# Two transformer stacks around a memory scan: attention output computed transposed, probabilities normalised on GpSimd

## Chip, cores and metric

The kernel runs on the 8 cores of one Trainium2 chip. Each core computes one of the 8 sequences by itself (256 tokens of 128 features); the cores exchange nothing. The metric is the device time of the slowest core in microseconds (us).

## The reference, cut

```python
def stack(x):                                   # DEPTH = 6 layers
    for i in range(6):
        x = attn_layer(shift_tokens(x), Wqkv[i], qs[i], ks[i], Wo[i]) + x
        x = ffn_layer(shift_tokens(x), ...) + x
    return x
# attn_layer: 16 heads of 64; q, k = l2norm(.) * scale, rotary; windows of 32 that look one window back
#   sim = q k^T * 8, masked;  attn = softmax(sim);  out = attn v;  out @ Wo
# ffn_layer: layer norm, (a, gate) = xn @ W1 + b1,  a * gelu(gate) @ W2 + b2
x = x + 0.5 * stack(layernorm(x))
x = x + memory_scan(layernorm(x))               # 256 sequential steps
x = x + 0.5 * stack(layernorm(x))
```

All in float32.

## The kernel before, in words

It is written by hand: every engine has one program in order, and semaphores join them. x stands with features on partitions and tokens in columns. Each stack has 12 *streams*: 6 layers times two halves of 128 tokens. A stack is a loop over 14 *slots*. In slot n three streams are at work: p = n+1 is projected (q, k, v, rotary, norms, turns), a = n has its attention, output product and residual, and f = n-1 its FFN, which ends in the new xs. The first slot of a stack has only p, the second a and p, the last but one a and f, the last f; ten have all three. Heads come in two groups u = 0, 1 of 8 heads (4 pairs c of 2 heads e), 512 columns each. Between the stacks the memory scan runs; nothing of the change lies in it.

What happens in a slot, by line:

- **Projection.** `project(p, i)` fills bank_p[i % 2], i = 0..5 being q0, k0, v0, q1, k1, v1 (PE, L864). ACT squares q and k (`fill`, L1066) or copies v to v_rows (L1059). DVE's `rotate(p, n)` (n = q0, k0, q1, k1) makes two products (L1212, L1216) once the square is done, and only after both may the bank be filled again. `square_sums` (L1224), `clamp` (L1228), `norms` on ACT (L1071, L1074). POOL's `turn` adds the products (L1372) and `norm_keys` (L1378) scales k. PE's `transpose_qk` (L879) turns the four tiles and ACT's `qk_out` (L1089) copies them. SP writes v_rows to v by 16 DMAs (`place_values`, L802).
- **Attention.** `scores(a, u)` (PE, L888, L896) fills bank_s; DVE takes maxima (L1235) and subtracts them (L1241); POOL multiplies with the norm of q (`scale_scores`, L1366); ACT `exps` (L1095); DVE `prob_sums` (L1246 sum, L1248 reciprocal); PE `probs_T` turns the probabilities into bank_t or bank_m (L909), ACT `probs_out` copies them (L1100); `attend(a, u)` (L926) multiplies with v into bank_o[e]; DVE `out_norm` (L1257) multiplies the output by the reciprocal sums; PE `out_T` (L935) turns it and ACT `out_out` (L1105) copies it to oT. `out_product(a)` (L945), DVE `residual` (L1266, L1267, tile fs), `means` (L956), ACT `ffn_square` (L1110) and `ffn_deviation` (L1114 Ln, L1117 Exp), then a table load.
- **FFN of f.** DVE `normalize` (L1273 fm, L1278 fn), PE `hidden` (L965, L968) into bank_o, ACT gelus (L1124), a table load, DVE `gate` (L1285), PE `ffn_out` (L975), DVE's xs (L1297, L1299), which the next projection waits for.

Every float32 product appears as two LDWEIGHTS and two MATMUL records (a turn as one each). The order within each queue is written out in loops over the slots; the diff shows it. In slots without a projection `keep_clock` issues spare matmuls (L294). SP loads the next layer's weights at the start of even slots (`load_projection`, L778, L780) and its output and FFN weights in odd ones (L786 to L790). `layer_tables` (L1358) on POOL builds the rotary table of a layer from its scales, once per layer.

Of the kernel before, what the change touches and what calls it, by code (L numbers as in the profile page):

```python
# [101 lines left out]
def build(nc, xT, w_qkv, w_o, w_1, w_2, smalls, scales, mem_w, consts, out, stacks=STACKS):  # L102
    ctx = ExitStack()
    with ctx:
# [63 lines left out]
        o = act_sb("o", [128, GROUPS, GROUP])  # L168
# [78 lines left out]
        s_full, pt_full, o_full, ot_full, f_full = sem("s_full"), sem("pt_full"), sem("o_full"), sem("ot_full"), sem("f_full")  # L247
# [7 lines left out]
        max_done, diff_done, sum_done, rsum_done, o_done = sem("max_done"), sem("diff_done"), sem("sum_done"), sem("rsum_done"), sem("o_done")  # L255
# [514 lines left out]
        def _(sp):  # L770
# [3 lines left out]
            def load_projection(layer):  # L774

                p = layer % 2
                wait(sp, proj_full, count(6, HALVES * (layer - 2) + 1, 5))
                sp.dma_start(wqkv[:, p, :], w_qkv[layer % LAYERS]).then_inc(wqkv_in[p], 16)  # L778
                wait(sp, rots_done, layer - 1)
                sp.dma_start(scale_in[:, p, :, :], scales[layer % LAYERS]).then_inc(scale_at[p], 16)  # L780
# [48 lines left out]
        def _(pe):  # L829
# [52 lines left out]
            def scores(s, u):  # L882

                _, p, j = place(s)
                pe.wait_ge(qk_done, count(4, s, 2 * u + 1))
                wait(pe, diff_done, count(2, s, u - 1))
                for e in range(2):
                    pe.matmul(bank_s[e][:, 0:256], identb[:, :], mask[:, j, :], start=True, stop=False, skip_group_check=True)  # L888
                for c in range(GROUP_PAIRS):
# [10 lines left out]
                last.then_inc(s_full, 1)  # L900
# [11 lines left out]
            def attend(s, u):  # L912
# [65 lines left out]
            for stack in range(stacks):  # L978
# [9 lines left out]
                for slot in slots(stack):  # L988
# [6 lines left out]
                    if a is not None:  # L995
                        scores(a, 1)
# [28 lines left out]
                    if a is not None:  # L1025
                        out_product(a)
# [414 lines left out]
```

## Time and profile before

| | |
|---|---|
| median of 3 runs | 920.28 us (919.47 to 923.63) |
| the profiled execution, its own time | 918.92 us |
| its span (first to last instruction, slowest core) | 917.1 us |
| spans of the 8 cores | 913.2 to 917.1 us |
| stack 1 / scan / stack 2 in the span | about 0 to 293 / 293 to 625 / 625 to 917 us |
| mean granted TensorE clock | 0.81 of full speed (1.00 in the stacks' slots, about 0.5 in the scan) |

The profiled execution's rows are of core 0, the slowest. Busy time is the time in which an engine executes; instructions of one engine overlap a little in the rows, as their durations include the pipeline's latency. A start time minus the start before it on the same engine is what an instruction occupies.

### The profile page before, as it was taken

What the parts mean: (1) busy time and instruction counts of PE and PEld (TensorE: products, weight loads), DVE (VectorE), ACT (ScalarE), POOL (GpSimd) and SP (SyncE); (2) the same over time, 40 slices, a digit from 0 to 9 for tenths busy, and PEclk for the clock granted to TensorE, in tenths of its full rate; (3) what the DMA queues carried; (4) which work ended last, traced back from release to release, by engine and by line L of the source; (5) the groups of instructions that cost most, each with busy time, mean ns of one, the idle gap of its engine ahead of it and who ended that gap; (6) DMA issues with size and microseconds to landing.
All of it is one profiled execution on the core that took longest, in us unless ns stands there. A gap on an engine that the chain in (4) does not pass through costs nothing.

```text
span 917.1 us, 24675 instructions; the slowest of 8 cores (913.2 to 917.1 us)
## 1 busy us (share of the span) xinstructions
PE 757.2 (83%) x9226; PEld 523.2 (57%) x9226; DVE 661.4 (72%) x2343; ACT 477.4 (52%) x1209; POOL 343.4 (37%) x592
## 2 busy tenths in 40 slices
PE   4888888888888668878788888877788888888887
PEld 1466655656667445556555655554455666566566
DVE  3677677677773888888878887884677776767774
ACT  2466666666663224444444444443466666666664
POOL 2444444444442642232223222222444444444440
PEclk9799999999999755555555555556799999999999
DMA  8414261525260000000000000000425152515230
GB/s 246 113 43 124 50 173 46 169 52 162 69 187 3 1 0 1 1 1 0 1 1 0 1 1 1 1 1 0 131 47 171 46 172 50 171 46 171 52 85 8
DMA packets 41855, 59.59 MB, mean 65 GB/s; under 512 B 8588, under 2 KB 27016, under 8 KB 40200
## 3 DMA queue, kind: packets, MB, share of 16 engines
q1 hardware_dynamic: 41736, 58.01, 23.0%
q8 instruction: 73, 1.20, 0.5%
q14 instruction: 46, 0.38, 0.1%
HBM read 34.26 MB, written 0.13 MB: 38 GB/s over the span
## 4 chain that ended last, share of the span: by engine, by line
DVE 26%; issue 16%; PE 12%; ACT 7%; POOL 6%; POOLq 0%; DVEq 0%; ACTq 0%
DVE poly L495 5%; PE bank_o L605 4%; DVE cap L499 4%; DVE res L528 3%; ACT root L626 3%; POOL diff L1366 3%; DVE prod L1216 3%; DVE bank_o L488 2%; PE bank_s L571 2%; PE bank_p L571 2%; DVE ssq L1224 2%; PE bank_p L864 1%; POOL turned L1378 1%; DVE prod L1212 1%; DVE fac L499 1%
## 5 line engine op out<-in xcount | busy, mean ns | idle before, releaser
L605 PE MATMUL bank_o<-terms,ones 128*128 128x40 f32 x512 | 162.8, 424 | 58.9 <-POOL terms L712 43.8
L605 PEld LDWEIGHTS bank_o<-terms,ones 128*128 128x128 f32 x512 | 127.4, 313 | 113.6 <-POOL terms L712 82.8
L864 PE MATMUL bank_p<-wqkv,xs 128*128 128x512 f32 x288 | 154.0, 645 | 26.9 <-DVE prod L1216 18.6
L1372 POOL TENSOR_TENSOR turned<-prod 128x512 f32<-128x512 f32 x96 | 121.3, 1274 | 75.5 <-DVE prod L1216 75.5
L712 POOL TENSOR_TENSOR terms<-fac 128x20 f32<-128x20 f32 x254 | 56.9, 224 | 192.5 <-DVE fac L499 191.3
L633 ACT ACTIVATE w_rows<-cap,res 128x20 f32<-128x20 f32 x256 | 80.0, 313 | 83.3 <-DVE cap L499 74.1
L1366 POOL TENSOR_TENSOR diff<-diff,rnorm 128x512 f32<-128x512 f32 x48 | 50.1, 1044 | 150.8 <-DVE diff L1241 150.8
L864 PEld LDWEIGHTS bank_p<-wqkv,xs 128*128 128x128 f32 x288 | 48.3, 194 | 89.4 <-DVE prod L1216 52.3
L626 ACT ACTIVATE root<-res 128x1 f32<-128x1 f32 x256 | 51.9, 203 | 88.2 <-DVE res L528 88.2
L1212 DVE TENSOR_TENSOR prod<-bank_p,rots 128x512 f32<-128x512 f32 x96 | 65.8, 685 | 33.3 <-ACT sq L1066 32.9
L1378 POOL TENSOR_TENSOR turned<-turned,rnorm 128x512 f32<-128x512 f32 x48 | 50.1, 1044 | 75.1 <-ACT rnorm L1074 75.1
L499 DVE SCALAR_TENSOR_TENSOR cap<-res,root 128x1 f32<-128x1 f32 x255 | 56.4, 221 | 23.3 <-ACT root L626 0.3
L1066 ACT ACTIVATE sq<-bank_p 128x512 f32<-128x512 f32 x96 | 55.8, 590 | 22.1 <-PE bank_p L864 20.5
L495 DVE TENSOR_TENSOR_SCAN poly<-w_rows,bank_o 128x40 f32<-128x40 f32 x256 | 60.5, 236 | 8.8
L1216 DVE TENSOR_TENSOR prod<-bank_p,rots 128x512 f32<-128x512 f32 x96 | 65.4, 681 | 0.0
L879 PE MATMUL bank_p<-const,turned 128*128 128x128 f32 x384 | 56.3, 279 | 10.0 <-DVE prod L1216 6.5
L1059 ACT ACTIVATE v_rows<-bank_p 128x512 f32<-128x512 f32 x48 | 28.7, 597 | 68.0 <-PE bank_p L864 68.0
L1224 DVE TENSOR_REDUCE ssq<-sq 128x8 f32<-128x512 f32 x96 | 62.7, 676 | 0.0
L879 PEld LDWEIGHTS bank_p<-const,turned 128*128 128x128 f32 x384 | 43.4, 142 | 18.2 <-DVE prod L1216 13.5
L1095 ACT ACTIVATE prob<-diff 128x512 f32<-128x512 f32 x48 | 30.2, 630 | 43.5 <-POOL diff L1366 43.3
L528 DVE TENSOR_TENSOR_SCAN res<-w_rows,poly 128x10 f32<-128x10 f32 x256 | 46.0, 180 | 7.7
L488 DVE TENSOR_TENSOR bank_o<-res,carry 128x4 f32<-128x4 f32 x256 | 42.3, 165 | 12.6 <-PE bank_o L605 10.7
(229 smaller groups left out, 1421.7 us busy)
## 6 DMA issues: line engine op xcount, KB each, us to landing
v<-v_rows SPq DMA_DIRECT2D x360, 64.0 KB
wqkv<-in_w_qkv SPq DMA_DIRECT2D x12, 1536.0 KB, 9.3
wo<-in_w_o SPq DMA_DIRECT2D x12, 512.0 KB, 5.4
w<-in_w SPq DMA_DIRECT2D x12, 341.0 KB
scale_in<-in_scales SPq DMA_DIRECT2D x12, 128.0 KB, 9.2
w<-in_w SPq DMA_DIRECT2D x12, 128.0 KB
const<-in_consts SPq DMA_DIRECT2D x1, 706.0 KB, 6.4
w<-in_w SPq DMA_DIRECT2D x12, 42.5 KB
```

Source lines behind the costliest of these rows:

```text
L495: dve.tensor_tensor_scan(g.poly[:, t % 2, :], w_row, bank_o[t % 2][:, 0:ROW], 0.0, ALU.mult, ALU.add).then_inc(scan_ready, 1)
L499: return dve.scalar_tensor_tensor(out=out, in0=in0, scalar=scalar, in1=in1, op0=op0, op1=op1)
L605: pe.matmul(bank_o[t % 2][:, 0:ROW], g.ones[:, :], g.terms[:, t, :], start=True, stop=True).then_inc(coef_full, 1)
L626: act.activation(g.root[:, t % 4:t % 4 + 1], now[:, TAU_AT:TAU_AT + 1], ACT.Sqrt).then_inc(root_done, 1)
L633: act.activation(g.w_rows[:, t % (2 * STEPS), :].rearrange("p (a b) -> p a b", b=SLOTS)[:, :, 1:3], g.cap[:, 0:1].unsqueeze(2).to_broadcas ...
L864: pe.matmul(bank_p[i % 2][:, :], xs[:, HALF * j:HALF * j + HALF], wqkv[:, p, at:at + GROUP], start=True, stop=True).then_inc(proj_full, 1)
L879: last = pe.transpose(bank_p[n % 2][:, 128 * c:128 * c + 128], turned[:, n, 128 * c:128 * c + 128], ident)
L1212: dve.tensor_tensor(prod[:, n % 2, 0, :].rearrange("p (h d) -> p h d", d=HEAD_DIM), bank, c_table, ALU.mult).then_inc(prod_done, 1)
L1216: dve.tensor_tensor(prod[:, n % 2, 1, :].rearrange("p (h r d) -> p h r d", h=GROUP_HEADS, r=2), swapped, s_table, ALU.mult)\
L1224: dve.tensor_reduce(ssq[:, u, kind, :], sq[:, n % 2, :].rearrange("p (h d) -> p h d", d=HEAD_DIM), AX.X, ALU.add).then_inc(ssq_done, 1)
L1366: pool.tensor_tensor(d, d, rnorm[:, s % 2, u, 0, :].unsqueeze(2).to_broadcast([128, GROUP_HEADS, 64]), ALU.mult).then_inc(scaled_done, 1)
L1372: pool.tensor_tensor(turned[:, n, :], prod[:, n % 2, 0, :], prod[:, n % 2, 1, :], ALU.add).then_inc(turned_done, 1)
```

## The change

The change concerns the stacks alone.

1. `out_norm` and the tile o are gone. POOL's new `norm_probs(a, u)` multiplies the probabilities by the reciprocal sums before they are turned. probs_T waits for it (semaphore normed).
2. `attend` swaps its operands: v (64x64) is loaded as weights and probT (64x32) streams, so the result comes out with head features on partitions, in bank_o[u], rows by e. `out_T` is gone, and out_out copies bank_o[u] straight to oT. attend(a, 1) no longer waits for out_norm.
3. `scores(a, 1)` is issued in halves around ffn_out; the maxima have a function of their own.
4. The order changes on PE (output product ahead of all turns of q and k, means between them), ACT (squares of q0 and k0 ahead of exps(a, 1); norms(p, 1) ahead of the q, k copies), DVE (ffn_out and prob_sums(a, 0) ahead of the second maxima), POOL and SP (scales before wqkv; a layer's table is built at the end of the slot before).

```diff
             def probs_T(s, u):
-                pe.wait_ge(prob_done, count(2, s, u))
-                wait(pe, ot_done, count(2, s - 1, u))
+                pe.wait_ge(normed, count(2, s, u))
+                wait(pe, pt_done, count(2, s - 1, u))
...
-                if u:
-                    pe.wait_ge(o_done, count(2, s, 0))
-                else:
+                if u == 0:
                     wait(pe, hid_done, count(3, s - 1, 2))
+                    wait(pe, ot_done, count(2, s - 1, 1))
...
-                            last = pe.matmul(bank_o[e][32 * g:32 * g + 32, 64 * c:64 * c + HEAD_DIM],
-                                             probT[rows, u, 128 * c + 32 * g:128 * c + 32 * g + 32],
-                                             v[rows, p, HALF_WINDOWS * j + g, d0:d0 + HEAD_DIM], start=True, stop=True)
+                            at = 128 * c + 32 * g
+                            last = pe.matmul(bank_o[u][rows, at:at + 32], v[rows, p, HALF_WINDOWS * j + g, d0:d0 + HEAD_DIM],
+                                             probT[rows, u, at:at + 32], start=True, stop=True)
...
+            def norm_probs(s, u):
+                pool.wait_ge(rsum_done, count(2, s, u))
+                pr = prob[:, u, :].rearrange("p (h k) -> p h k", k=64)
+                pool.tensor_tensor(pr, pr, rsum[:, u, :].unsqueeze(2).to_broadcast([128, GROUP_HEADS, 64]), ALU.mult).then_inc(normed, 1)
```

The orders of one slot, before and after (the conditions left out; p, a, f are the streams):

```
PE before:  scores a0 | hidden f | scores a1 | ffn_out f | probs_T a0 | project 0,1 | probs_T a1 | attend a0
            | project 2,3,4 | attend a1 | out_T a0 | project 5 | out_T a1 | transpose_qk 0,1 | out_product a
            | transpose_qk 2 | means a0 | transpose_qk 3 | means a1
PE after:   scores a0 | hidden f | scores a1 first half | ffn_out f | scores a1 second half | project 0,1
            | probs_T a0 | project 2,3 | attend a0 | probs_T a1 | project 4 | attend a1 | project 5
            | out_product a | transpose_qk 0 | means a0 | transpose_qk 1 | means a1 | transpose_qk 2,3
ACT before: gelus f | exps a0, a1 | probs_out a0 | fill 0,1 | probs_out a1 | fill 2,3 | norms 0 | fill 4,5
            | out_out a1, a0 | qk_out 0,1 | norms 1 | ffn_square | qk_out 2 | ffn_deviation, table | qk_out 3
ACT after:  gelus f | exps a0 | fill 0,1 | exps a1 | probs_out a0 | fill 2 | out_out a0 | fill 3 | probs_out a1
            | fill 4 | norms 0 | out_out a1 | fill 5 | norms 1 | qk_out 0 | ffn_square | qk_out 1
            | ffn_deviation, table | qk_out 2,3
DVE before: normalize f | maxima, shift a0 | gate f | maxima, shift a1 | ffn_out f | prob_sums a0 | rotate 0,1
            | square_sums 0 | prob_sums a1 | out_norm a0 | square_sums 1 | clamp 0 | rotate 2 | out_norm a1
            | rotate 3 | square_sums 2,3 | clamp 1 | residual a
DVE after:  normalize f | maxima, shift a0 | gate f | ffn_out f | prob_sums a0 | maxima, shift a1 | rotate 0,1
            | prob_sums a1 | square_sums 0,1 | clamp 0 | rotate 2,3 | square_sums 2,3 | clamp 1 | residual a
POOL before: scale_scores a0, a1 | table (even p) | turn 0,1 | norm_keys 0 | turn 2,3 | norm_keys 1
POOL after: scale_scores a0 | norm_probs a0 | scale_scores a1 | turn 0 | norm_probs a1 | turn 1,2 | norm_keys 0
            | turn 3 | norm_keys 1 | table of the next layer (odd p)
```

## Rows read from the trace of the kernel before

**Rows 1.** The page's first part: busy time of each engine over the span.

```profile
span 917.1 us, 24675 instructions; the slowest of 8 cores (913.2 to 917.1 us)
...
PE 757.2 (83%) x9226; PEld 523.2 (57%) x9226; DVE 661.4 (72%) x2343; ACT 477.4 (52%) x1209; POOL 343.4 (37%) x592
```

**Rows 2.** Order of time: first and last normalize of each stack's full slots.

```profile
51.94 0.29 DVE L1273 TENSOR_TENSOR fm<-bank_m,fr 128x128 f32<-128x128 f32 x1 [2.18 <-ACT fr L1117]
...
271.13 0.29 DVE L1273 TENSOR_TENSOR fm<-bank_m,fr 128x128 f32<-128x128 f32 x1 [2.18 <-ACT fr L1117]
...
672.83 0.29 DVE L1273 TENSOR_TENSOR fm<-bank_m,fr 128x128 f32<-128x128 f32 x1 [2.18 <-ACT fr L1117]
...
891.93 0.29 DVE L1273 TENSOR_TENSOR fm<-bank_m,fr 128x128 f32<-128x128 f32 x1 [2.18 <-ACT fr L1117]
```

**Rows 3.** Busy time per engine (count), clock, DMA, in a window one slot long.

```profile
145.37:167.21 21.84, 19.27 (x343) 13.04 (x343) 16.04 (x40) 13.80 (x28) 10.42 (x10) 1.00 0.36 88
```

**Rows 4.** Order of time, one slot: start, length, instruction, count, [idle before <- releaser].

```profile
161.65 0.29 DVE L1273 TENSOR_TENSOR fm<-bank_m,fr 128x128 f32<-128x128 f32 x1 [2.18 <-ACT fr L1117]
...
166.33 0.33 DVE L1297 SCALAR_TENSOR_TENSOR xs<-bank_m,small,fs 64x128 f32<-64x128 f32 x1
...
169.20 0.69 DVE L1212 TENSOR_TENSOR prod<-bank_p,rots 128x512 f32<-128x512 f32 x1 [1.20 <-ACT sq L1066]
...
171.74 0.30 PEld L864 LDWEIGHTS bank_p<-wqkv,xs 128*128 128x128 f32 x2 [0.90 <-DVE prod L1216]
...
173.89 0.72 PEld L926 LDWEIGHTS bank_o<-v,probT 64*32 64x32 f32 x64 [0.99 <-issue]
...
174.48 0.69 DVE L1212 TENSOR_TENSOR prod<-bank_p,rots 128x512 f32<-128x512 f32 x1
...
175.82 0.30 PEld L864 LDWEIGHTS bank_p<-wqkv,xs 128*128 128x128 f32 x2 [0.70 <-DVE prod L1216]
...
178.63 1.86 PEld L945 LDWEIGHTS bank_m<-oT,wo 128*128 128x128 f32 x16
178.66 2.02 PE L945 MATMUL bank_m<-oT,wo 128*128 128x128 f32 x16
...
180.72 0.28 DVE L1266 TENSOR_TENSOR fs<-xs,bank_m 64x128 f32<-64x128 f32 x1 [1.70 <-PE bank_m L945]
...
183.50 0.29 DVE L1273 TENSOR_TENSOR fm<-bank_m,fr 128x128 f32<-128x128 f32 x1 [2.18 <-ACT fr L1117]
```

**Rows 5.** Single lines, all instances: ns min/median/max, forms.

```profile
L1257 DVE TENSOR_TENSOR o<-bank_o,rsum x96: 385/415/425, 41.0 to 902.2; 128x256 f32<-128x256 f32 x96
...
L1366 POOL TENSOR_TENSOR diff<-diff,rnorm x48: 1042/1044/1046, 31.2 to 896.9; 128x512 f32<-128x512 f32 x48
```

**Rows 6.** Weight loads of 64 and of 128 columns: in time, and single lines.

```profile
301.40 0.19 PEld L312 LDWEIGHTS bank_p<-yn,memw 128*64 128x64 f32 x2 [0.36 <-DVE yn L396]
301.97 0.30 PEld L313 LDWEIGHTS bank_s<-yn,memw 128*128 128x128 f32 x2 [0.39 <-issue]
...
L312 PEld LDWEIGHTS bank_p<-yn,memw x2: 133/134/136, 301.4 to 301.5; 128*64 128x64 f32 x2
...
L945 PEld LDWEIGHTS bank_m<-oT,wo x384: 186/192/192, 47.1 to 906.2; 128*128 128x128 f32 x192
```

**Rows 7.** Order of time, the last slot with attention (no projection); fm before is in rows 2.

```profile
897.94 0.63 ACT L1095 ACTIVATE prob<-diff 128x512 f32<-128x512 f32 x1 [1.42 <-POOL diff L1366]
...
904.54 1.86 PEld L945 LDWEIGHTS bank_m<-oT,wo 128*128 128x128 f32 x16 [0.58 <-ACT oT L1105]
```

**Rows 8.** Order of time, start of the first stack.

```profile
13.47 0.50 PEld L864 LDWEIGHTS bank_p<-wqkv,xs 128*128 128x128 f32 x2 [2.72 <-issue]
...
15.58 0.60 ACT L1066 ACTIVATE sq<-bank_p 128x512 f32<-128x512 f32 x1 [3.15 <-PE bank_p L864]
...
37.21 0.69 DVE L1212 TENSOR_TENSOR prod<-bank_p,rots 128x512 f32<-128x512 f32 x1 [1.96 <-ACT sq L1066]
```

**Rows 9.** DMA issues: KB each, median us from issue to landing.

```profile
scale_in<-in_scales SPq DMA_DIRECT2D x12, 128.0 KB, 9.2
```

More of the change, by code:

```diff
@@ L880, in transpose_qk, with scores @@
                 last.then_inc(turned_T, 1)
-            def scores(s, u):
+            def scores(s, u, part=None):
                 _, p, j = place(s)
+                pairs = range(GROUP_PAIRS) if part is None else range(2 * part, 2 * part + 2)
                 pe.wait_ge(qk_done, count(4, s, 2 * u + 1))
[L886 to L889, printed above, removed]
+                if part != 1:
+                    wait(pe, diff_done, count(2, s, u - 1))
+                    for e in range(2):
+                        pe.matmul(bank_s[e][:, 0:256], identb[:, :], mask[:, j, :], start=True, stop=False, skip_group_check=True)
+                for c in pairs:
                     for g in range(HALF_WINDOWS):
@@ L1000, in _ @@
                     if a is not None:
-                        probs_T(a, 0)
+                        scores(a, 1, 1)
                         keep_clock(pe, 10 * alone, SPARE_STACK)
@@ L1006, in _ @@
                     if a is not None:
-                        probs_T(a, 1)
-                        attend(a, 0)
+                        probs_T(a, 0)
                         keep_clock(pe, 6 * alone, SPARE_STACK)
@@ L1012, in _ @@
                         project(p, 3)
+                    if a is not None:
+                        attend(a, 0)
+                        probs_T(a, 1)
+                    if p is not None:
                         project(p, 4)
@@ L1093, in exps @@
                 wait(act, pt_full, count(2, s - 1, u))
-                wait(act, sum_done, count(2, s - 1, u))
                 act.activation(prob[:, u, :], diff[:, u, :], ACT.Exp).then_inc(prob_done, 1)
@@ L1138, in _ @@
                         exps(a, 0)
-                        exps(a, 1)
-                        probs_out(a, 0)
                     if p is not None:
@@ L1248, in prob_sums @@
                 dve.reciprocal(rsum[:, u, :], psum[:, u, :]).then_inc(rsum_done, 1)
-            def out_norm(s, u):
-                dve.wait_ge(o_full, count(2, s, u))
-                dve.wait_ge(rsum_done, count(2, s, u))
-                wait(dve, ot_full, count(2, s - 1, u))
-                for e in range(2):
-                    o3 = bank_o[e][:, 0:256].rearrange("p (c d) -> p c d", c=GROUP_PAIRS)
-                    r = rsum[:, u, :].rearrange("p (c e) -> p c e", e=2)[:, :, e]
-                    last = dve.tensor_tensor(o[:, u, :].rearrange("p (c e d) -> p c e d", c=GROUP_PAIRS, e=2)[:, :, e, :], o3,
-                                             r.unsqueeze(2).to_broadcast([128, GROUP_PAIRS, HEAD_DIM]), ALU.mult)
-                last.then_inc(o_done, 1)
             def residual(s):
@@ L1335, in _ @@
                         rotate(p, 2)
-                    if a is not None:
-                        out_norm(a, 1)
-                    if p is not None:
                         rotate(p, 3)
@@ L1386, in _ @@
                         scale_scores(a, 0)
+                        norm_probs(a, 0)
                         scale_scores(a, 1)
-                    if p is not None and p % HALVES == 0:
-                        layer_tables(p // HALVES)
+                    if p == 0:
+                        layer_tables(0)
                     if p is not None:
                         turn(p, 0)
+                    if a is not None:
+                        norm_probs(a, 1)
+                    if p is not None:
                         turn(p, 1)
+                        turn(p, 2)
                         norm_keys(p, 0)
-                        turn(p, 2)
                         turn(p, 3)
                         norm_keys(p, 1)
+                        if p % HALVES and p // HALVES + 1 < stacks * LAYERS:
+                            layer_tables(p // HALVES + 1)
     return nc
```

70 lines of the change are left out of this document (34 added, 36 removed).

## The prediction

> **What bounds the kernel now.** I read the views in this order: the page's busy shares, windows of single slots, the order of time through one slot, the loads of TensorE by shape, and the two unusual slots of a stack. The page says that no engine is full over the span: PE is busy 83%, DVE 72% [rows 1]. That mean covers three things, two stacks and the memory scan between them, and the change touches only the stacks. Inside a stack the slots repeat. From the first to the last normalize of a stack ten slots take 219.1 us, in both stacks alike, 21.91 each [rows 2]. In one of them PE is busy 19.3 of 21.84 us, DVE 16, ACT 13.8, POOL 10.4, at full granted clock [rows 3]. So a slot is not the length of any engine's work: it is a loop of latencies through five strict queues. What a step costs is what it adds to that loop.
>
> The loop stands in [rows 4]; I count from the first normalize instruction (fm, 161.65), so that "at 7.55" is 169.20. fm, the scores and the FFN lead to the new xs at 4.68 and 5.04; rotate(p,0) starts at 7.55, released by ACT's square; project 3 loads its weights at 10.09; rotate(p,2) starts at 12.83, behind psum and out_norm(a,0) on DVE; it releases project 5 at 14.17; behind that project's v copy ACT copies oT twice, and the output product starts at 16.98; the residual (fs) at 19.07; from there square, mean, Ln and Exp lead to the next fm at 21.85.
>
> **The change, part by part.** I walk the new order with the durations of the same rows.
>
> *Gone.* out_norm was four DVE instructions of 0.415 us per slot [rows 5]; the output's turns were eight PE transposes, about 1.1 us of PE; the wait of attend(a,1) for o_done goes too.
>
> *Scores and FFN.* Turns of q1 and k1 now come after means(a,1), so scores(a,0) is full about 0.6 us later (1.18 instead of 0.59), and ACT has two copies ahead of the gelus instead of one (interval 0.48): hid ends 0.2 later. Against it xs no longer queues behind DVE's second maxima and shift. Sum: xs starts at 4.53 instead of 4.68 and its pair ends at 5.27. Then psum and reciprocal (0.85) and the second maxima and shift (four instructions of 0.415, 1.33 as they overlap; out_norm's form and length [rows 5]) stand on DVE ahead of rotate(p,0): 5.27 + 2.18 = 7.45, a gain of 0.10. The half-split scores put ffn_out ahead of their second half; the score that is late (full at about 4.7) is not wanted by DVE before 6.1.
>
> *GpSimd.* norm_probs is POOL's 128x512 multiply, 1.04 us like the scaling of the scores [rows 5], 2.1 us per slot on an engine with 11 us to spare. It makes probs_T(a,0) wait until 7.4, where PE would stand until 8.8 for rotate(p,0) anyway, and probs_T(a,1) until 12.0. Behind norm_probs(a,1) in POOL's queue waits turn(p,1), ready for rotate(p,3) at 13.1, not late. So it costs nothing as long as attend(a,0) keeps PE until 12.0 or later; without that cover it sets probs_T(a,1) and can cost a few tenths. The spread of the POOL row (1042 to 1046 ns over 48) shows no disturbance by the DVE work that runs beside it.
>
> *Attention transposed: the number that decides.* Both versions issue 32 products per group, 64 load and matmul records. Before, a load holds 32 columns (probT), 64 columns stream, and eight 64x32 tiles work side by side. After, the load holds 64 columns (v), 32 stream, and only two 64x64 tiles are used (rows and output partitions both by e), so each takes 32 records in a row. No row shows this form. Its price comes from two sides. A 128-column load takes 107 ns (two of them in 0.30 with a last one of 189), a 64-column load 55 ns (two in 0.19, last 134) [rows 6]. The output product keeps a pace of 0.112 us per record (16 loads in 1.86 us, less 0.19 for the last) with load and stream both of 128 columns [rows 4, 6]: the next load runs beside the stream, and about 5 ns are added. A stream of 32 columns takes 27 ns at the pace of those 128 (107). So the record is paced by its load: 53.5 + 4.7 = 58 ns. Attention is full 0.05 + 31 x 0.058 + 0.2 = 2.05 us after its first load, where it now takes 0.92 (loads for 0.72, the last product 0.2 behind them) [rows 4]: 1.13 more, twice a slot. Lower bound: stream alone, 29 ns a record, 0.22 more; an even lower one, nothing more. Upper bounds: load and stream in turn, 85 ns a record, 1.95 more; both tiles sharing one load path, 64 x 58 ns, 3.0 more. I take 1.13, the nearest rows.
>
> *Where it lands.* rotate(p,0) at 7.45 gives project 3 at 9.99. It streams until 10.95, attend(a,0) loads at 11.03 and is full at 13.08. On ACT out_out(a,0) now stands ahead of fill(p,3), the square that rotate(p,2) needs: 13.10, square at 13.58, rotate(p,2) at 14.18 instead of 12.83. That is where the DVE time saved by out_norm (DVE could be there at 12.1) is spent. probT(a,1) follows at 14.08, attend(a,1) loads at 14.72, holds PE until 16.66 and is full at 16.77. project 5 was ready at 15.5 and waits for PE: 16.66 to 17.59. The output product (oT is ready at 17.4) runs behind it, fs at 19.58 instead of 19.07. The tail of 2.78 us is as before, plus 0.04 for the copy of k0 ahead of Ln: next fm at 22.40. **22.40 against 21.85: +0.55 per slot**, times 20: +11.0 us.
>
> *The other slots.* In the slot without projections (one per stack) nothing hides normalisation: exps(a,1), now behind psum and norm_probs, ends at 9.3 instead of 6.6 (897.94 + 0.63); then psum, reciprocal and norm_probs(a,1) until 11.4, attend(a,1) full at 15.2, output product at 15.9 where it is at 12.6 now [rows 2, 7]: +3.3, twice, +6.6. In a stack's first slot (no FFN) the squares no longer wait for exps(a,1) and probs_out(a,0): the scores end at 32.7, the first square came 2.1 us after its projection's load at the clock of the start (13.47 to 15.58) and takes 0.6, so rotate(p,0) starts at about 35.5 instead of 37.21, of which attention takes back most: fm at about 50.8 instead of 51.94 [rows 2, 8], -1.1, twice, -2.2.
>
> *DMA.* The scales are now issued ahead of wqkv and their table is built a slot early, last on POOL. Issued at about 5 and landing within 9.2 [rows 9], they are there at 14.3; POOL comes to the table at 20. The 1.27 us of the table end before POOL's next scores. The 16 v copies leave as v_rows come and take 11 us of SP; wqkv and the FFN's weights stay inside the two slots they have. Nothing.
>
> Sum: 11.0 + 6.6 - 2.2 = +15.4 us. The profiled execution took 918.92 us around a span of 917.1; with the sum 934.3. The median of the runs is 920.28, 1.4 above it: **935.7 us**.
>
> The sum leans on one length. Each us on an attention moves a full slot by about 1.9 (both lie on the loop) and the others by 2, 45.7 us per us over the 24 slots with attention. It is zero at 1.13 - 15.4/45.7 = 0.79 us more per attention.
>
> **Rivals.**
> 1. *Loads of 64 columns don't pace the record* (the opposite sign). If streaming alone did, attention costs 0.22 more: 15.4 - 0.91 x 45.7 = -26: 894 us; with nothing more at all, 884. For it: the eight tiles of the old form start a load every 9 ns, far faster than one load path could, and DVE, PE and out_norm's waits really go. Against: in the rows a 64-column load does take 55 ns, and each tile has to take its own in turn. It decides where the record stays below about 47 ns.
> 2. *Load and stream of a tile exclude each other*, 53.5 + 26.7 + 4.7 = 85 ns per record, 1.95 more: +53, 973 us; if the tiles share one load path 1021. Against: in the output product 16 loads of 107 ns and 16 streams of 107 ns fit into 2.05 us, all on the same rows [rows 4, 6]. The Trainium skill (TensorE: Matmul & The Clock Gate, "The mechanism") states this exclusion: a load overlaps matmuls in flight only when it goes to another row group. By that rule the time would be the 973 us of this rival; the output product's row disagrees with it.
> 3. *No measurable difference*: the walk is off by half a us per slot, as where v_rows or a square escapes ACT's queue and the longer attention lies in an idle stretch of PE (PE waits 2.5 us per slot). 918 to 925.
>
> **How the numbers follow.** A run tells about 0.5% (4.6 us) from no change. Load-paced as worked out: 0.62, range 924 to 950 (0.25 us per slot either way, and 52 to 64 ns a record). Rival 1: 0.23. Rival 2: 0.10. Rival 3: 0.05. Range with the other sign in it, 889 to 954; rival 2 and the lowest bound of rival 1 are left out. Faster 0.25 (rival 1 and a little of the walk's error), same 0.06, slower 0.69.
>
> **What would show it.** Attention's 64 loads in the form 64*64, 58 ns apart within a tile, 1.9 us from first to last instead of 0.7; rotate(p,2) released by the square, that square by out_out(a,0); project 5 no longer released by rotate(p,2) but queued on PE; fm to fm 22.4. If attention's loads take under 1.4 us, the sign is wrong; if over 2.2, the size is.

## The result, and the profile after

The changed kernel takes 951.54 us (median of 4 runs, 949.72 to 952.05), the kernel before beside it 920.00. The ratio is 1.0331, with a 95% interval of 1.0301 to 1.0361: slower. The direction was forecast, but the loss is 31.5 us where 15.4 were worked out. The time lies in the wide range of 889 to 954 and just outside the 924 to 950 that was given for the path worked out. In some executions the cores of one die show a lower granted clock and the time is some per cent longer: ratios and intervals leave these out, the medians below include them.

Line numbers differ in the changed kernel: attend is L927, the output product L938, fm L1261. This is the page of its profiled execution (951.71 us, slowest core 7), first part:

```profile
span 949.9 us, 24218 instructions; the slowest of 8 cores (941.9 to 949.9 us)
...
PE 791.7 (83%) x9034; PEld 561.0 (59%) x9034; DVE 678.8 (71%) x2247; ACT 487.7 (51%) x1209; POOL 391.3 (41%) x640
```

Against [rows 1] PE has 192 matmuls fewer (the output's turns) and is busy 34 us longer. One full slot in order of time, core 7, from fm to fm (columns as in [rows 4]):

```profile
165.76 0.29 DVE L1261 TENSOR_TENSOR fm<-bank_m,fr 128x128 f32<-128x128 f32 x1 [2.25 <-ACT fr L1109]
...
170.35 0.34 DVE L1285 SCALAR_TENSOR_TENSOR xs<-bank_m,small,fs 64x128 f32<-64x128 f32 x1 [1.03 <-PE bank_m L968]
...
173.41 0.68 DVE L1208 TENSOR_TENSOR prod<-bank_p,rots 128x512 f32<-128x512 f32 x1
...
174.74 2.32 PE L863 MATMUL bank_p<-wqkv,xs 128*128 128x512 f32 x4 [0.87 <-DVE prod L1212]
...
176.99 1.95 PEld L927 LDWEIGHTS bank_o<-probT,v 64*64 64x64 f32 x64 [0.76 <-issue]
176.99 2.06 PE L927 MATMUL bank_o<-probT,v 64*64 64x32 f32 x64
177.79 1.27 POOL L1361 TENSOR_TENSOR turned<-prod 128x512 f32<-128x512 f32 x1
177.90 1.19 DVE L1224 TENSOR_SCALAR ssq<-ssq 128x16 f32<-128x16 f32 x1
...
179.09 0.60 ACT L1097 ACTIVATE oT<-bank_o 128x512 f32<-128x512 f32 x1 [2.59 <-PE bank_o L927]
...
179.59 0.59 ACT L1059 ACTIVATE sq<-bank_p 128x512 f32<-128x512 f32 x1
...
180.21 0.69 DVE L1208 TENSOR_TENSOR prod<-bank_p,rots 128x512 f32<-128x512 f32 x1 [1.13 <-ACT sq L1059]
...
180.72 1.94 PEld L927 LDWEIGHTS bank_o<-probT,v 64*64 64x64 f32 x64 [1.06 <-ACT probT L1092]
...
182.71 1.13 PE L863 MATMUL bank_p<-wqkv,xs 128*128 128x512 f32 x2
...
183.49 1.93 PEld L938 LDWEIGHTS bank_m<-oT,wo 128*128 128x128 f32 x16 [0.49 <-issue]
...
185.66 0.28 DVE L1254 TENSOR_TENSOR fs<-xs,bank_m 64x128 f32<-64x128 f32 x1 [0.55 <-PE bank_m L938]
...
188.51 0.29 DVE L1261 TENSOR_TENSOR fm<-bank_m,fr 128x128 f32<-128x128 f32 x1 [2.25 <-ACT fr L1109]
```

The slot takes 22.75 us where it took 21.85 [rows 4]. Attention is 64 loads of 64 columns, full 2.06 us after its first. rotate(p,2) (180.21) is released by the square, and that one stands behind the copy of oT (179.09). Two windows show how full TensorE now is between projection 2 and the residual. First the changed kernel, core 7, where both attentions lie in this stretch; then the kernel before, core 0, where the first attention stands ahead of projection 2 (columns as in [rows 3]):

```profile
174.74:185.62 10.88, 10.58 (x158) 7.59 (x159) 9.14 (x14) 5.74 (x13) 7.03 (x6) 1.00 0.44 150
```

```profile
170.55:180.68 10.13, 9.11 (x106) 5.81 (x107) 8.37 (x18) 5.17 (x12) 6.69 (x6) 1.00 0.53 164
```

TensorE idled 1.0 us there before and idles 0.3 now. In this part of the slot it is close to being the bound.

The other place is the slot without projections, one per stack. Its rows, the second stack's on core 7, between the fm of its start and the next, and the window of its second attention:

```profile
916.87 0.29 DVE L1261 TENSOR_TENSOR fm<-bank_m,fr 128x128 f32<-128x128 f32 x1 [2.25 <-ACT fr L1109]
...
924.33 0.42 PEld L911 LDWEIGHTS bank_t<-const,prob 128*128 128x128 f32 x4 [1.60 <-POOL prob L1355]
...
926.93 1.95 PEld L927 LDWEIGHTS bank_o<-probT,v 64*64 64x64 f32 x64 [1.57 <-ACT probT L1092]
...
930.53 3.49 PEld L927 LDWEIGHTS bank_o<-probT,v 64*64 64x64 f32 x64 [1.09 <-ACT probT L1092]
...
935.77 3.62 PE L938 MATMUL bank_m<-oT,wo 128*128 128x128 f32 x16
...
942.22 0.29 DVE L1261 TENSOR_TENSOR fm<-bank_m,fr 128x128 f32<-128x128 f32 x1 [2.18 <-ACT fr L1109]
```

```profile
930.30:934.50 4.20, 3.96 (x67) 3.78 (x68) 0.00 (x0) 0.48 (x2) 0.00 (x0) 0.50 0.00 0
```

The first attention takes its usual 1.95 us of loads. Ahead of the second, TensorE waited 1.60 us for GpSimd's normalisation and 1.57 and 1.09 for copies of probT, and the granted clock then is 0.50: the lower level, 1.2 GHz. The second attention takes 3.49 us for the same 64 loads, the output product 3.62 where it takes 1.95. This slot lasts 25.35 us, where it lasted 17.47. Of the 16 slots without projections (two on each of eight cores) four keep the full clock and last 21.03; eleven last 25.3 to 26.8, one 23.8.

So the 32.8 us between the two spans (949.9 and 917.1) are: 20 full slots by 0.84, 16.9; two slots without projections, 15.7; all else 0.2.

### The profile page after: what moved, and what is told of

The parts are those of the page before. It is cut to its first block, busy times and chain, and to the rows that moved or that the text cites. A ratio compares the mean times of both kernels' runs of the same rounds, so it can differ in the third digit from the quotient of the medians.

```text
span 949.9 us, 24218 instructions; the slowest of 8 cores (941.9 to 949.9 us)
## 1 busy us (share of the span) xinstructions
PE 791.7 (83%) x9034; PEld 561.0 (59%) x9034; DVE 678.8 (71%) x2247; ACT 487.7 (51%) x1209; POOL 391.3 (41%) x640
## 4 chain that ended last, share of the span: by engine, by line
PE 28%; DVE 27%; issue 6%; ACT 5%; POOL 2%; DVEq 0%; ACTq 0%; POOLq 0%
PE bank_o L927 5%; DVE poly L494 5%; PE bank_o L604 4%; DVE cap L498 3%; DVE res L527 3%; ACT root L625 3%; PE bank_p L863 3%; PE bank_m L938 2%; DVE bank_o L487 2%; PE bank_p L878 2%; PE bank_s L570 2%; PE bank_p L570 2%; DVE prod L1212 2%; DVE prod L1208 1%; PE bank_m L968 1%
## 5 line engine op out<-in xcount | busy, mean ns | idle before, releaser
L927 PEld LDWEIGHTS bank_o<-probT,v 64*64 64x64 f32 x3072 | 96.9, 139 | 45.3 <-ACT probT L1092 28.6
L927 PE MATMUL bank_o<-probT,v 64*64 64x32 f32 x3072 | 102.3, 223 | 9.0 <-ACT probT L1092 9.0
L863 PEld LDWEIGHTS bank_p<-wqkv,xs 128*128 128x128 f32 x288 | 45.9, 192 | 83.1 <-DVE prod L1212 53.7
L1355 POOL TENSOR_TENSOR prob<-prob,rsum 128x512 f32<-128x512 f32 x48 | 50.0, 1042 | 83.0 <-DVE rsum L1247 83.0
L1059 ACT ACTIVATE sq<-bank_p 128x512 f32<-128x512 f32 x96 | 57.8, 602 | 47.2 <-PE bank_p L863 45.7
L1097 ACT ACTIVATE oT<-bank_o 128x512 f32<-128x512 f32 x48 | 28.7, 598 | 96.3 <-PE bank_o L927 96.3
L1220 DVE TENSOR_REDUCE ssq<-sq 128x8 f32<-128x512 f32 x96 | 60.2, 669 | 0.0
L1367 POOL TENSOR_TENSOR turned<-turned,rnorm 128x512 f32<-128x512 f32 x48 | 50.0, 1041 | 16.9 <-ACT rnorm L1067 16.9
L1224 DVE TENSOR_SCALAR ssq<-ssq 128x16 f32<-128x16 f32 x48 | 55.1, 1148 | 1.7
```

Of the source, the lines that this page charges most:

```text
L863: pe.matmul(bank_p[i % 2][:, :], xs[:, HALF * j:HALF * j + HALF], wqkv[:, p, at:at + GROUP], start=True, stop=True).then_inc(proj_full, 1)
L927: last = pe.matmul(bank_o[u][rows, at:at + 32], v[rows, p, HALF_WINDOWS * j + g, d0:d0 + HEAD_DIM], probT[rows, u, at:at + 32], start=True ...
L1220: dve.tensor_reduce(ssq[:, u, kind, :], sq[:, n % 2, :].rearrange("p (h d) -> p h d", d=HEAD_DIM), AX.X, ALU.add).then_inc(ssq_done, 1)
```

## The experiments

A run of the kernel before stood beside each: 920.0 to 921.0 us. Slot lengths are fm to fm from each run's trace.

**1. Each product split in two of 32 features, 128 records on four tiles.**

```
- last = pe.matmul(bank_o[u][rows, at:at + 32], v[rows, ..., d0:d0 + 64], probT[rows, u, at:at + 32], ...)
+ for h in (0, 32):
+     last = pe.matmul(bank_o[u][64*e+h:64*e+h+32, at:at + 32], v[rows, ..., d0+h:d0+h+32], probT[rows, u, at:at + 32], ...)
```

> The changed kernel, with each product of attention split into two of 32 head features: 128 load and matmul records per group instead of 64, on four 64x32 tiles instead of two 64x64 tiles, the same output. Theory: every tile takes its loads one after the other, 0.83 ns per column plus 5 ns, and different tiles don't disturb each other. Then a record of 32 columns takes 31 ns, each tile still has 32 of them, and the loads of one attention last about 1.1 us instead of 1.95. Both attentions lie on the slot's loop: a slot of about 21.2 instead of 22.75 us, and the kernel at 912 to 922 instead of 951.5. Rival: all loads share one path or the columns loaded are what counts (4096 in both versions): 1.95 us as before, 951. Second rival: the number of records sets the time: 3.9 us, and over 1030.

Measured 951.38 us, ratio 1.0331 (1.0307 to 1.0354): nothing gained. Order of time, core 7:

```profile
172.99 1.31 PE L928 MATMUL bank_o<-probT,v 64*32 64x32 f32 x128
...
175.97 0.52 PE L928 MATMUL bank_o<-probT,v 64*32 64x32 f32 x37 [0.23 <-ACT probT L1094]
...
177.69 1.02 PE L928 MATMUL bank_o<-probT,v 64*32 64x32 f32 x91 [1.19 <-issue]
```

An undisturbed attention does become short, 1.31 us where 1.1 was expected, although it loads as many columns in all: what counts is the columns of each tile. But in others TensorE stops in the middle, here for 1.19 us, and waits for nothing that the profile shows; on this core there are 19 such stops of 0.35 to 1.75 us in 48 attentions. Full slots scatter between 21.5 and 27.5. The program has 30362 instructions instead of 24218, and its instruction queue moved 96 packets instead of 72. That fits a shortage of instructions; it isn't shown by itself. As the stops hide what the shorter attention is worth, the time of this run doesn't tell it; run 6 does.

**2. More fillers in the slots without projections**, none elsewhere.

```
- keep_clock(pe, 10 * alone, SPARE_STACK)    # ahead of the projections
+ keep_clock(pe, 21 * alone, SPARE_STACK)
- keep_clock(pe, 6 * alone, SPARE_STACK)     # behind probs_T(a, 0)
+ keep_clock(pe, 18 * alone, SPARE_STACK)
+ keep_clock(pe, 9 * alone, SPARE_STACK)     # ahead of attend(a, 1)
```

> The changed kernel with more spare matmuls in the two slots without projections (21 instead of 10, 18 instead of 6, 9 new ones ahead of the second attention), which fill PE's waits and delay nothing. Theory: 4.5 of the 7.9 us that such a slot lost come from TensorE's granted clock, which falls to its lower level there (attention 3.6 instead of 2.05 us, output product 3.6 instead of 2.0), because PE waits more than before. Expected: both attentions at 2.05 us, that slot 20.8 instead of 25.3, 9 us less in all: 942. Rival: the slot is long by its chain of waits alone: 951, or a little more for the spares.

Measured 943.89 us, ratio 1.0250 (1.0235 to 1.0266), 7.6 less than the change. Order of time, core 5:

```profile
912.91 0.29 DVE L1262 TENSOR_TENSOR fm<-bank_m,fr 128x128 f32<-128x128 f32 x1 [2.25 <-ACT fr L1110]
...
926.53 1.94 PEld L927 LDWEIGHTS bank_o<-probT,v 64*64 64x64 f32 x64 [0.21 <-ACT probT L1093]
...
934.17 0.29 DVE L1262 TENSOR_TENSOR fm<-bank_m,fr 128x128 f32<-128x128 f32 x1 [2.18 <-ACT fr L1110]
```

The slot takes 21.26 us on every core and in both stacks; full slots stay at 22.75. The fall of the clock is worth about 8 us.

**3. The square of k1 ahead of the copy of the result on ACT.**

```
                         fill(p, 2)
+                        fill(p, 3)
                     if a is not None:
                         out_out(a, 0)
-                    if p is not None:
-                        fill(p, 3)
```

> The changed kernel with one move in ACT's queue: the square of q1 ahead of the copy of attention 0's output. Theory: the output copy waits until attention is full (13.3 us into the slot) and holds the square, which was ready at 11.6; with the move the output copy and the turned probabilities come 0.4 earlier, attention 1 too, and the slot is 0.4 shorter: 943. rotate(p,2) then starts when the clamp ends (13.3) instead of 14.45, and is off the loop. Rival: rotate(p,2) is the loop: 1.1 per slot, 929. Second rival: PE's own order holds it: 951.

Measured 946.45 us, ratio 1.0276 (1.0256 to 1.0296). Full slots take 22.46, 0.29 less where 0.4 was expected: the position of that square is worth 5 to 6 of the 31 us.

**4. The clamp of the key norms on GpSimd instead of VectorE** (L1224, which had grown from 0.17 to 1.19 us; before, core 0:)

```profile
174.40 0.17 DVE L1228 TENSOR_SCALAR ssq<-ssq 128x16 f32<-128x16 f32 x1
```

```
- dve.tensor_scalar(ssq[:, u, :, :], ssq[:, u, :, :], NORM_FLOOR, LN_SHIFT, ALU.max, ALU.mult)
+ pool.tensor_scalar(ssq[:, u, :, :], ssq[:, u, :, :], NORM_FLOOR, LN_SHIFT, ALU.max, ALU.mult)
```

> The changed kernel with the clamp of the square sums (128x16, two per slot) on POOL instead of DVE. On DVE each took 1.19 us instead of 0.17 as in the kernel before, and each ended when a POOL instruction ended that had begun just before it. Theory: DVE waited for POOL, so two times 1.0 us of DVE's time go, but both lie in DVE's idle time (ahead of rotate(p,2), which waits for a square, and at the slot's end, where the norm is not last): 951, at most 3 less. Rival: they are part of the loop: up to 1 us per slot, 931 to 941.

Measured 955.61 us, ratio 1.0380 (1.0361 to 1.0399). Full slots stay at 22.76: the long clamp hides behind the wait for the square. The 4 us more are not in them. The slots without projections have no clamp, but their length varies with the clock: in the profiled execution (953.1 us) four of the 16 take 26.6 to 26.9 us at a mean granted clock of 0.74 or 0.75, in the change's only one, and the slowest core has two of them, 3.0 us more than the change's slowest core. Whether that is all of the 4 us is not shown.

**5. Runs 2 and 3 together.**

> Both edits that gained by themselves: fillers that keep TensorE's clock up in the slots without projections, and the square of k1 ahead of the copy of the attention result on ACT. If they act on different stretches, they add up: full slots of 22.46 us and slots without projection of 21.25, 951.5 - 7.6 - 20 x 0.29 = 938 us. If the rest of the loss is the attention's length, no such reordering comes near 920.

Measured 937.58 us, ratio 1.0194 (1.0170 to 1.0218). They add up: 22.46 and 21.26 us. What is left is 17 us over the kernel before. Between projection 2 and the residual TensorE is now busy nearly all the time, 10.54 of 10.61 us on core 7:

```profile
172.27:182.88 10.61, 10.54 (x158) 7.63 (x159) 8.21 (x14) 6.00 (x13) 7.74 (x7) 1.00 0.43 145
```

**6. Loads of 32 columns, the same 64 records.** It leaves out half of each head's features; the empty halves of the result banks are zeroed once per stack.

```
- last = pe.matmul(bank_o[u][rows, at:at + 32], v[rows, ..., d0:d0 + HEAD_DIM], probT[...], ...)
+ last = pe.matmul(bank_o[u][64*e:64*e + 32, at:at + 32], v[rows, ..., d0:d0 + 32], probT[...], ...)
```

> Leaves work out: each of the 64 records of an attention loads 32 of the 64 head features, so half of the result is missing; records, order and waits are those of the changed kernel (and one memset of each result bank per stack, about 2.6 us on VectorE). Theory that the load paces the record: 32 columns take 27 ns, a stream of 32 columns 27 ns, so 32 to 41 ns a record and tile, an attention of 1.0 to 1.3 us instead of 2.05, and by 1.9 us of slot per us of attention full slots of 20.9 to 21.4, 906 to 921 us. Rival, the records themselves (their number, TensorE's supply of instructions) set the length, as the stalls of the split kernel hint: attention stays near 1.9 us, 945 us or more.

Measured 916.46 us, ratio 0.9942 (0.9922 to 0.9962), about 35 less than the change. Order of time, core 7:

```profile
158.53 0.29 DVE L1261 TENSOR_TENSOR fm<-bank_m,fr 128x128 f32<-128x128 f32 x1 [2.25 <-ACT fr L1109]
...
169.75 1.09 PEld L927 LDWEIGHTS bank_o<-probT,v 64*32 64x32 f32 x64 [0.76 <-issue]
169.75 1.20 PE L927 MATMUL bank_o<-probT,v 64*32 64x32 f32 x64
...
179.77 0.29 DVE L1261 TENSOR_TENSOR fm<-bank_m,fr 128x128 f32<-128x128 f32 x1 [2.25 <-ACT fr L1109]
```

Streamed columns, records, order and waits are as in the change; the loads are half as wide, and with them the tiles and their output, which the run can't tell apart. Per tile the loads follow each other at (1.09 - 0.11) / 31 = 32 ns instead of 58.5. The 26.5 ns between are 32 columns at 0.83 ns, the pace of the 128-column loads of [rows 6]: the load paces the record. The full slot falls from 22.76 to 21.26, 1.50 us for 0.86 us less on each of two attentions: 1.74 us of slot per us of attention, where 1.9 was forecast. The slots without projections mostly take 20.5 here instead of 25.35. The run also splits the change, by an estimate that takes the 1.74 to hold down to the old length: an attention took 0.87 us before (median of 48) and takes 2.06, so it costs 1.19 x 1.74 = 2.07 us more per slot, and everything else in the change together gives 1.22 back; the balance is the 0.85 measured.

**7. One part alone: the kernel before with the output product and the means ahead of the turns of q and k**, and ACT's copies in the order that goes with it.

```
+                        out_product(a)
                     if p is not None:
                         transpose_qk(p, 0)
-                        transpose_qk(p, 1)
-                    if a is not None:
-                        out_product(a)
-                    if p is not None:
-                        transpose_qk(p, 2)
...
                         means(a, 0)
-                        transpose_qk(p, 3)
+                        transpose_qk(p, 1)
                         means(a, 1)
+                        transpose_qk(p, 2)
+                        transpose_qk(p, 3)
```

> The kernel before with one part of the change alone: output product and means ahead of the turns of q and k on TensorE, and the copies on ACT in the order that goes with it. In the kernel before the product starts 0.07 us after its second input copy, so standing ahead of the turns gives nothing by itself. Theory: full slots within 0.1 of 21.90, the later turns of q1 and k1 cost 0 to 0.2 at the scores: 918 to 924 us. Rival, that this reordering is a gain hidden in the changed kernel by the attention: 0.3 or more less per slot, under 915 us.

Measured 934.37 us, ratio 1.0152 (1.0135 to 1.0169). The expectation of no change was wrong; so was the rival. Most full slots take 22.42 to 22.45 us, others up to 25.8, and the mean over the cores is 22.68; those without projections take 17.93. What lengthens the others is not shown. Core 7, from a normalize on:

```profile
185.44 0.29 DVE L1272 TENSOR_TENSOR fm<-bank_m,fr 128x128 f32<-128x128 f32 x1 [2.25 <-ACT fr L1116]
...
187.21 0.59 ACT L1088 ACTIVATE k<-bank_p 128x512 f32<-128x512 f32 x1
...
188.09 0.13 PEld L888 LDWEIGHTS bank_s<-mask,identb 128*128 128x128 bf16 x2 [0.27 <-ACT k L1088]
...
189.22 0.74 PEld L975 LDWEIGHTS bank_m<-hid,w 128*128 128x128 f32 x6
...
190.66 0.33 DVE L1296 SCALAR_TENSOR_TENSOR xs<-bank_m,small,fs 64x128 f32<-64x128 f32 x1
```

And of the kernel before, core 0, where fm is at 161.65:

```profile
165.00 0.74 PEld L975 LDWEIGHTS bank_m<-hid,w 128*128 128x128 f32 x6 [0.20 <-DVE hid L1285]
```

The copy of k1 now stands 1.77 us behind fm. It holds back the scores of group 1, and behind these waits the FFN's second product: its loads start 3.78 us after fm, 3.35 before (165.00 - 161.65). xs comes at 5.22 instead of 4.68, and these 0.54 us are what most slots lost. In the change that copy is as late (167.54 against fm at 165.76), but with the scores cut in halves and xs ahead of the second maxima xs comes at 4.59. The parts of the change lean on each other.

**8. The same, and on ACT the result's first half copied ahead of the last value copy.**

```
                         fill(p, 4)
+                    if a is not None:
+                        out_out(a, 0)
+                    if p is not None:
                         fill(p, 5)
                     if a is not None:
                         out_out(a, 1)
-                        out_out(a, 0)
```

> The kernel before with the output product ahead of the turns, and on ACT the first half's result copied ahead of the last value copy (its input is there at 175.36, ACT idles from 175.65 to 176.99 in the slot shown; now both copies stand in a row from 177.48 to 178.56). Theory: oT is complete 0.5 us earlier and everything behind it follows: full slots 21.4, 20 x 0.5 = 10 us less, 910 us. If rotate and the squares of the next slot bound the loop instead, the gain is under 3 us.

Measured 919.48 us, ratio 0.9985 (0.9973 to 0.9996). The 910 us expected were missed. Against run 7 the early copy gives 15 to 16 us, full slots 22.00 on average; against the kernel before it only pays for run 7's loss.

**9. The early copy, with one turn ahead of the product and three behind it**: TensorE's order is turn of q0, product, turn of k0, first mean, turn of q1, second mean, turn of k1. On ACT norms(p, 1) stands between the copies of q0 and k0.

```
                         transpose_qk(p, 0)
-                        transpose_qk(p, 1)
                     if a is not None:
                         out_product(a)
                     if p is not None:
-                        transpose_qk(p, 2)
+                        transpose_qk(p, 1)
...
                         means(a, 0)
-                        transpose_qk(p, 3)
+                        transpose_qk(p, 2)
                         means(a, 1)
+                        transpose_qk(p, 3)
```

> The kernel before with the early copy of the first half's result on ACT, as in the last run, but with the turn of q0 ahead of the output product on TensorE, then the turns of k0, q1, k1 behind product, first and second mean. The run with the product first lost its gain because the turn of k1 came two turns later, its copy ended 0.6 us later on ACT, and the scores of group 1, which stand ahead of the FFN's second product, held that back. Here three turns fit beside the waits of the tail. Theory: the product starts about 0.5 us earlier than in the kernel before, k1 is late by one turn only: full slots of 21.4 to 21.6, 909 to 914 us. Rival, the k copy costs the same as before: no gain, 918 to 922.

Measured 909.79 us, ratio 0.9884 (0.9860 to 0.9909): faster than both kernels, and full slots mostly 21.45 to 21.5. Core 7:

```profile
115.47 0.29 DVE L1276 TENSOR_TENSOR fm<-bank_m,fr 128x128 f32<-128x128 f32 x1 [2.25 <-ACT fr L1118]
...
116.75 0.60 ACT L1090 ACTIVATE k<-bank_p 128x512 f32<-128x512 f32 x1
...
129.38 0.59 ACT L1106 ACTIVATE oT<-bank_t 128x512 f32<-128x512 f32 x1
...
131.31 0.59 ACT L1106 ACTIVATE oT<-bank_m 128x512 f32<-128x512 f32 x1
...
131.97 1.86 PEld L945 LDWEIGHTS bank_m<-oT,wo 128*128 128x128 f32 x16
...
136.91 0.29 DVE L1276 TENSOR_TENSOR fm<-bank_m,fr 128x128 f32<-128x128 f32 x1 [2.25 <-ACT fr L1118]
```

The copy of k1 stands 1.28 us behind fm, as in the kernel before, and the first copy of oT has left the path. The product's loads start 16.50 us after fm, 0.48 earlier than in [rows 4]; the tail is 0.07 longer, and the slot takes 21.44 instead of 21.85.

**10. In addition xs ahead of the second maxima on VectorE (a part of the change)**, the squares ahead of the second Exp, the second turn of probabilities behind projection 3.

```
                         gate(f)
-                    if a is not None:
-                        shift_scores(a, 1)
-                    if f is not None:
                         ffn_out(f)
                     if a is not None:
                         prob_sums(a, 0)
+                        shift_scores(a, 1)
```

> The same with one more part of the change: the FFN's sum (xs) ahead of the second maxima and shift on VectorE, the squares of q0 and k0 ahead of the second Exp on ACT, the turn of the second probabilities behind projection 3. xs starts 0.3 us earlier, and rotate(p,0) at 7.3 instead of 7.55: 0.2 less a slot, 905 to 910 us. Rival: the second group's probabilities come late (attend(a,1) after 13.2 instead of 12.24) and take it back.

Measured 947.17 us, ratio 1.0259 (1.0214 to 1.0305). The slots alternate: 21.24 us, less than in any complete kernel so far, and 23.8 to 26.2. In the long ones, core 7:

```profile
147.26 1.04 POOL L1373 TENSOR_TENSOR diff<-diff,rnorm 128x512 f32<-128x512 f32 x1 [4.43 <-DVE diff L1250]
148.26 1.26 POOL L1365 TENSOR_TENSOR rots<-const,scale_in 128x512 f32<-128x512 f32 x1
...
149.62 0.69 DVE L1221 TENSOR_TENSOR prod<-bank_p,rots 128x512 f32<-128x512 f32 x1 [2.43 <-issue]
```

rotate(p,0) waits for the rotation table, which GpSimd builds behind the scaling of the second scores, and this has come later. Neither the theory nor the rival had named it. That is not all: only two of the ten long slots on this core keep the full clock, and they take 23.8 us; the other eight take 24.6 to 26.0 at a mean granted clock of 0.87 to 0.93. In the slot shown, which keeps its clock, TensorE waits 2.96 us ahead of projection 2 for rotate(p,0). So part of what this run lost is the clock, as in the slots without projections of the change.

**11. Run 5 with the clamp in a form with two tensor inputs.**

```
- dve.tensor_scalar(ssq[:, u, :, :], ssq[:, u, :, :], NORM_FLOOR, LN_SHIFT, ALU.max, ALU.mult)
+ dve.scalar_tensor_tensor(out=ssq[:, u, :, :], in0=ssq[:, u, :, :], scalar=LN_SHIFT, in1=floors, op0=ALU.mult, op1=ALU.max)
```

> The changed kernel with both gains (clock fillers, square first; 937.6 us), and the clamp of the key norms written as an instruction with two tensor inputs instead of one. In the changed kernel the one-input form (128x16) takes 1.19 us instead of 0.17 and ends when GpSimd's turn of the keys ends. Theory A: it waits for GpSimd because of its form (one input, SBUF to SBUF); with two inputs it takes about 0.2 us beside the same GpSimd work, and rotate(p,2) starts with the square of k1, 0.6 to 0.7 us earlier. Theory B: any small VectorE instruction there waits: 1.2 us again. Time by theory A: TensorE is full from projection 2 to the output product (172.27 to 182.88 in the slot read), so the earlier rotate(p,2) gives nothing, 936 to 939 us; the rival, that rotate(p,2) sets the loop, gives up to 20 x 0.6 = 12 us less, 926.

Measured 937.71 us, ratio 1.0197 (1.0159 to 1.0235), the time of run 5. Core 7:

```profile
175.00 1.27 POOL L1363 TENSOR_TENSOR turned<-prod 128x512 f32<-128x512 f32 x1
175.11 1.19 DVE L1225 SCALAR_TENSOR_TENSOR ssq<-ssq,floors 128x16 f32<-128x16 f32 x1
```

Theory A fell: the two-input form waits just as long, until GpSimd's turn ends (176.27 and 176.30). As the wait did not go away, the run doesn't tell what an earlier rotate(p,2) would give.

**12. Run 10 with the rotation table built a slot early and its scales loaded ahead of wqkv, both as in the change**; the slots without projections keep the old order.

```
                        turn(p, 3)
                        norm_keys(p, 1)
+                       if p % HALVES and p // HALVES + 1 < stacks * LAYERS:
+                           layer_tables(p // HALVES + 1)
```

> The kernel of the last run but one (FFN's sum ahead of the second maxima) with one more part of the change: the rotation table built at the end of GpSimd's queue a slot early, its scales loaded ahead of wqkv. In that run odd slots took 21.24 us, less than any other kernel's, and even ones 24.6, because GpSimd's table (needed by rotate(p,0)) stood behind the late scaling of scores; the slots without projections took 19.8 and keep the order of the kernel before here. Theory: all full slots at 21.24, those without projections at 17.0: 909.8 - 20 x 0.28 = 904 us, perhaps 2 us less with the first slots. Rival: the scales arrive too late or the table delays GpSimd's next scores, even slots stay above 22: 915 us or more.

Measured 903.43 us, ratio 0.9807 (0.9781 to 0.9833). Core 7:

```profile
155.88 0.29 DVE L1286 TENSOR_TENSOR fm<-bank_m,fr 128x128 f32<-128x128 f32 x1 [2.25 <-ACT fr L1122]
...
174.73 1.26 POOL L1373 TENSOR_TENSOR rots<-const,scale_in 128x512 f32<-128x512 f32 x1
...
177.20 0.29 DVE L1286 TENSOR_TENSOR fm<-bank_m,fr 128x128 f32<-128x128 f32 x1 [2.25 <-ACT fr L1122]
```

Full slots take 21.24 to 21.3 with few exceptions, those without projections 17.0 on this core. On other cores they take up to 17.8. The clock stays up in every slot of core 7. Attention in its old form, with orders taken from the change (the table, xs ahead of the maxima, the output product moved up, though behind one turn, the second Exp behind squares, the second turn of probabilities behind projection 3) and the early copy: 1.9% faster than the kernel before, the fastest version here.

## Why the prediction was right, and where it was off

The direction and its cause were right: attention's loads pace it, and that costs more than the rest gives back. The size was not: the loss is twice the one worked out. Both main terms erred the same way, the full slots by 0.29 us each, where the range of 924 to 950 allowed 0.25, and the slots without projections by 4.6 each on the slowest core. That 951.5 is still inside 889 to 954 is owed to the margin and not to the working.

**Attention: right.** 58 ns a record were forecast from the loads of [rows 6] and 2.05 us to full; measured are (1.95 - 0.135) / 31 = 58.5 ns and 2.06. Run 6 shows the cause. The increase is 1.19 instead of 1.13, as the attention before takes 0.87 in the median and not 0.92. Rivals 1 (load doesn't pace) and 2 (load and stream in turn, 85 ns) are out: 58.5 ns is less than a load of 53.5 and a stream of 27 in turn, and run 6's 32 ns less than two times 27. The rule of the Trainium skill behind rival 2 (TensorE: Matmul & The Clock Gate, "The mechanism"), that a load overlaps running matmuls only in another row group, disagrees with this trace. The same section also names a background weight buffer into which a load can go ahead; that would fit, and no run here shows whether it is so.

**The slot without projections: the step that failed.** Its chain of late steps was sized at +3.3, and with the clock up it is +3.56 (21.03 against 17.47). But the step took all its durations from rows at full granted clock and did not ask what TensorE's longer waits do to the clock. On core 7 it is +7.9, twice: 15.7 instead of 6.6. Run 2 shows it. Of the 17.4 us by which the sum fell short of the two spans' difference this is 9.1; the full slots are 5.9, the first slots 2.4.

**The full slot: a term mis-sized.** +0.55 forecast, +0.84 measured, 16.9 us instead of 11.0. The walk's order of events was right along its path, down to the square behind the copy of oT, which run 3 prices at 0.29. The intervals were cut too short: rotate(p,0) came at 7.65 instead of 7.45 (xs 0.06 late, and the work between xs and rotate 2.33 instead of 2.18); attend(a,0) at 11.23 instead of 11.03; rotate(p,2) at 14.45 instead of 14.18; fs at 19.90 instead of 19.58; fm at 22.75 instead of 22.40. 0.20 of the 0.35 had been lost by rotate(p,0). (The walk started from a slot of 21.85, and the slots average 21.91, which takes 0.06 off the difference.) "A gain of 0.10" there was a loss of 0.10.

**The first slots: too high.** -1.1 twice was forecast. Averaged over the eight cores the first fm came 0.8 us earlier and the stretch between the stacks' slots was 0.7 shorter, 1.5 in all; on the cores that were slowest in each profile 0.2 was lost.

**GpSimd: right in cost, one thing not seen.** norm_probs takes 1.04 us and delays nothing in full slots. That VectorE's clamp would now fall beside a turn on GpSimd and last 1.19 us was not forecast; in run 4 the full slots are as long without it, so it costs them nothing in this order.

**The sensitivity** of a full slot was forecast at 1.9 us per us of attention and is 1.74, so by an estimate from run 6 (an attention 0.33 us longer than before, slots 0.64 shorter) full slots would break even with an attention 0.33 + 0.64 / 1.74 = 0.70 us longer; 0.79 was forecast over all slots.

## What to carry to other kernels

Before a small product is turned round, count for each tile of the array the columns that it loads, not those that it streams: when eight tiles with 32 columns become two with 64, the loads set the time. Where a change makes TensorE wait in a stretch with little work, look at the granted clock there, and price the work behind the wait at both levels. And try the parts of a bundle apart: a selection of this one's orders, with one copy moved forward besides, was worth 1.9% without the new attention, although the output product ahead of all turns, with the means and copies that go with it, cost 1.5% by itself, and the orders added in run 10 cost 4% on top of run 9 until the table had moved too and the slots without projections had their old order back.

## What the hardware showed that was not expected

- A VectorE instruction of 0.17 us (128x16, SBUF to SBUF) takes 1.19 when it starts just behind a GpSimd addition of 1.27, and ends with it, in the one-input and in the two-input form; a reduction (128x512) beside such an addition keeps its 0.68. The Trainium skill (SBUF — State Buffer, "Who interferes with whom") says that VectorE with two SBUF inputs, or in a two-port mode, and a GpSimd instruction that reads SBUF exclude each other, that the first one wins, and that reductions never contend. This trace agrees for GpSimd starting first and for reductions; VectorE starting first, and whether the one-input form runs in a two-port mode, no run here shows.
- In the slots without projections the clock fell to its lower level on some cores and stacks and not on others (four slots of 21.03 us, eleven of 25.3 and more), with one program. On core 7, second stack, TensorE had waited no longer than 1.6 us at a time in that slot before it fell.
- Twice the records in two thirds of the attention time brought stops of up to 1.75 us in the middle of a row of products, at 30362 instructions. What stops TensorE there is not shown.
